# A graph network kernel: the largest score of a node's edges, found by numbering edges instead of masking with one-hots

### What does this kernel compute?

```
h = _layernorm(x, ln_gamma[l], ln_beta[l])
scores = leaky_relu(s_h[src] + s_t[dst] + s_r[edge_type])
m = segment_max(scores, src)
e = exp(scores - m[src]);  z = segment_sum(e, src);  w = e / z[src]
for _ in range(3):
    Z = segment_sum(0.85 * w * Z[dst], src) + 0.15 * h
ent = Z @ W_o[l] + x
```

### What was edited?

1. Every edge gets a number: how many earlier slots of its chunk have the same source. `NTH` = 10 numbers (0 to 9) are allowed; with a larger one the program takes `general_path`. No pair of tiles in this input has more than 9 edges of one source, so the largest number is at most 8. The numbers are made in the one-hot stage: for each half unit (4 chunks) PE multiplies the chunk's turned source one-hot with itself (`liken`, which gives 1 where two slots have the same source), adds -1 where the other slot is not earlier, ACT clips at zero (`sift`), and PE sums over the slots (`tally`). DVE copies the numbers at the end of a tile (`keep_places`).
2. In exchange ACT copies no counts any more, DVE copies all seven units' counts, and `OD` is not stored, so three stores a tile are left. The stage and the one ahead of it now run before the branch instead of in `fast_path`, and a small block after it (`most`) finds out whether a number is too large.
3. In attention DVE compares the edge's number with 0 to 9 (`hot`, 500 elements) and multiplies with its shifted score (`cells`, 10 x 2 x 50 = 1000 elements, bf16). ACT copies them so that a chunk's 20 values lie together (`arrange`). PE multiplies each chunk with its plain source one-hot (`place`, 50 matmuls of 20 columns): in PSUM every node has 10 cells per chunk and head, each filled by one edge at most. DVE takes the largest of 500 cells twice per head (`top`). The picked maximum has one bf16 part instead of three. The 40 products on ACT, the products and maxima on DVE, and the turn are gone.
4. The attention loop is unrolled by four tiles; `OST` has four buffers; SP issues `OS` one tile later than the other two.

The core of the diff for the one-hot stage (PE's body and ACT's body were loops of their own and are now stages of `skewed`):

```diff
-                    skewed(dve, NM, [(0, mark), (-2, keep)])
+                    skewed(dve, NM, [(0, mark), (-2, keep), (-3, keep_places)])
...
-                    tile_pairs(pe, body)
+                    def liken(h):
+                        def f(t, n, i):
...
+                            after(pe, copied, t, 4 * NM, 2 * (NM * n + i) + 1, True)
+                            after(pe, sifted, t, 2 * NG4, NG4 * n + g, True)
+                            nc.tensor.matmul(psQ[:, 0:m * T], identb[:, :], later[:, 0:m, :].rearrange("p c e -> p (c e)"), start=True, stop=False,
+                                             skip_group_check=True)
+                            for j in range(m):
+                                o = (8 * i + 4 * h + j) * T
+                                last = nc.tensor.matmul(psQ[:, j * T:(j + 1) * T], out8[:, n, 0, o:o + T], out8[:, n, 0, o:o + T], start=False,
+                                                        stop=(j == m - 1), skip_group_check=True)
+                            last.then_inc(likened, 1)
+                            if g > 0:
+                                tally(t, n, g - 1)
...
+                    skewed(pe, NM, [(0, turn(0)), (-1, liken(0)), (0, turn(1)), (-1, liken(1)), (0, add_counts)])
...
-                                if i % 2 == 0:
-                                    nc.scalar.activation(*keep_counts(act, t, n, i), ACT.Copy).then_inc(kept_a, 1)
...
-                            for k in range(4):
+                            after(act, likened, t, 2 * NG4, g + 1, True)
+                            after(act, tallied, t, 2 * NG4, g - 1, True)
+                            nc.scalar.activation(same8[:, g % 2, 0:m * T], psQ[:, 0:m * T], ACT.Relu, saturate=False).then_inc(sifted, 1)
...
+                            for k in range(3):
...
+                    skewed(act, NM, [(0, copy(0)), (-1, sift(0)), (0, copy(1)), (-1, sift(1)), (0, store)])
```

And for attention:

```diff
-                        skewed(pe, 1, [(1, pick_target), (-1, turn), (-1, pick_top), (1, pick_source)])
+                        def place(t, n, i):
+                            after(pe, sources_in[n % 2], t, 32, 16 * (n // 2) + 16, True)
+                            once(pe, arranged_, t, n, 1)
+                            once(pe, toped, t, n, 0)
+                            for c in range(SC):
+                                o = cell_ps[:, c // HALF, 0:HALF * HJ].rearrange("p (h c j) -> p c h j", h=H, j=NTH)
+                                last = nc.tensor.matmul(o[:, c % HALF, :, :], oss[:, n % 2, c * T:(c + 1) * T],
+                                                        moved[:, n % 2, c, :], start=True, stop=True, skip_group_check=True)
+                            last.then_inc(placed_, 1)
...
+                        skewed(pe, 1, [(1, pick), (-1, pick_top), (0, place)], NT, G)
...
+                            nc.vector.tensor_tensor(cells[:, n % 2, :, :, :], hot[:, :, :].unsqueeze(1).to_broadcast([T, H, NTH, SC]),
+                                                    shifted[:, :, :].unsqueeze(2).to_broadcast([T, H, NTH, SC]), ALU.mult).then_inc(celled, 1)
...
-                        skewed(dve, 1, [(0, scan(range(0, 2))), (-1, top), (0, scan(range(2, 6))), (-1, under),
-                                        (0, scan(range(6, NG4 - 2))), (1, get_scores), (0, scan(range(NG4 - 2, NG4))), (0, largest)])
+                        skewed(dve, 1, [(1, get_scores), (-1, under), (0, top)], NT, G)
...
-                                for j in range(4):
-                                    for h in range(H):
-                                        c = 4 * k + j
-                                        last = nc.scalar.activation(prod_a[:, a, j, h, :], ot[:, n, 1, c * T:(c + 1) * T], ACT.Copy,
-                                                                    scale=shifted[:, n, c, h:h + 1])
...
+                            nc.scalar.activation(moved[:, n % 2, :, :], cells[:, n % 2, :, :, :].rearrange("p h j c -> p c (h j)"),
+                                                 ACT.Copy).then_inc(arranged_, 1)
...
-                        skewed(act, 1, [(1, stage), (0, multiply), (-1, weights)])
+                        skewed(act, 1, [(1, stage), (1, arrange), (-1, weights)], NT, G)
```

More of the change, by code:

```diff
@@ L65, in tile_pairs, with skewed @@
     body(NT // 2, (0,))
-def skewed(eng, per, stages, tiles=NT):
+def skewed(eng, per, stages, tiles=NT, group=2):
     most, least = max(a for a, _ in stages), min(a for a, _ in stages)
-    last = (tiles - 1) // 2
-    units = (tiles - 2 * last) * per
+    last = (tiles - 1) // group
+    units = (tiles - group * last) * per
     def step(t, k, end):
@@ L79, in step @@
                 continue
-            over, kk = divmod(kk, 2 * per)
+            over, kk = divmod(kk, group * per)
             f(t + over if over else t, kk // per, kk % per)
-    for k in range(-most, 2 * per):
+    for k in range(-most, group * per):
         step(0, k, None)
@@ L85, in skewed @@
         with eng.Fori(1, last) as t:
-            for k in range(2 * per):
+            for k in range(group * per):
                 step(t, k, None)
@@ L2170, in attention @@
[L2170 to L2177 removed]
+                    sources_in = [sem(f"sources_in{i}") for i in range(2)]
@@ new lines, in attention, with once @@
+                    slots_in = [sem(f"slots_in{i}") for i in range(G)]
+                    (staged, picked, taken, s_chain, celled, arranged_, placed_, toped, topped, undered, below_, expd, setup) = map(
+                        sem, ["staged", "picked", "taken", "s_chain", "cells_made", "cells_moved", "cells_placed", "top_found", "topped",
+                              "undered", "below", "expd", "setup"])
+                    block = ctx.enter_context(nc.Block())
+                    def once(eng, sem, t, n, off):
+                        after(eng, sem, t, G, n + off, eng is not nc.vector)
@@ L2189, in _, with load @@
-                        tile_pairs(sp, body)
+                        def load(t, n, i):
+                            tile = bass.ds(t * G + n, 1)
+                            once(sp, picked, t, n, -1)
+                            sp.dma_start(otd[:, n % 2, :].bitcast(U8), onehots8[ODT, tile, :, :].rearrange("a p w -> (a p) w")
+                                         ).then_inc(targets_in[n % 2], 16)
+                            once(sp, undered, t, n, 1 - G)
+                            sp.dma_start(ots[:, n, :].bitcast(U8), onehots8[OST, tile, :, :].rearrange("a p w -> (a p) w")
+                                         ).then_inc(slots_in[n], 16)
@@ L2236, in _ @@
                         ln.step(nc.vector.tensor_scalar(shift[:, 3:4], shift[:, 2:3], 0.01, 1.0, ALU.mult, ALU.add))
+                        ln.step(nc.vector.tensor_scalar(order[:, :, :], iota1[:, 0:NTH].unsqueeze(2).to_broadcast([T, NTH, SC]), 1.0, None, ALU.subtract))
                         def get_scores(t, n, i):
-                            after(dve, picked, t, 2, n + 1)
+                            once(dve, picked, t, n, 1)
                             for b in range(2):
```

668 lines of the change are left out of this document (334 added, 334 removed).

### Where does the old version spend its time?

The page is one execution under the profiler, slowest core; times in us unless marked ns, Lnnn a source line. Parts: engine busy times, 40 slices in busy tenths (PEclk is TensorE's granted clock), DMA queues, the critical chain, the costliest instruction groups (busy, mean ns, idle before and its releaser), DMA issues. The chain is left out here.

```text
span 5296.5 us, 133785 instructions
## 1 busy us (share of the span) xinstructions
PE 3467.4 (65%) x51164; PEld 3121.4 (59%) x51179; DVE 4506.1 (85%) x5378; ACT 3303.1 (62%) x4520; POOL 160.0 (3%) x113
## 2 busy tenths in 40 slices
PE   1667587777942222688799799432225887997995
PEld 0566576664522221577799799212224776997994
DVE  4999688982148999999999999469999998998995
ACT  1999417772015656688688688245656885886883
POOL 0333200000000000000000000000000000000000
PEclk9666658888755555899899899555557998998996
DMA  1111265556403333332233233023332332332330
GB/s 34 57 54 59 98 265 217 228 231 222 155 0 119 124 117 105 106 106 98 94 112 104 94 111 105 0 97 114 122 119 94 106 111 81 112 111 84 114 113 25
DMA packets 118932, 585.26 MB, mean 111 GB/s; under 512 B 21746, under 2 KB 22770, under 8 KB 115564
## 3 DMA queue, kind: packets, MB, share of 16 engines
q1 hardware_dynamic: 104364, 501.02, 27.3%
q10 hardware_dynamic: 14400, 81.93, 3.8%
HBM read 479.37 MB, written 103.53 MB: 110 GB/s over the span
## 5 line engine op out<-in xcount | busy, mean ns | idle before, releaser
L2070 PE MATMUL f_l_spread_gps<-f__parts,f_l_spread_ot 128*128 128x128 bf16 (+1 forms) x22500 | 1193.4, 211 | 172.6 <-DMA f_l_spread_ot<-onehots 138.6
L2130 ACT ACTIVATE f_l_spread_halves<-f_l_spread_gw 128x1280 fp32r<-128x1280 f32 (+1 forms) x750 | 957.9, 1277 | 552.0 <-PE f_l_spread_aps L2081 331.5
L2070 PEld LDWEIGHTS f_l_spread_gps<-f__parts,f_l_spread_ot 128*128 128x128 fp8e4 x22500 | 1086.2, 98 | 238.2 <-DMA f_l_spread_ot<-onehots 139.6
L2081 PE MATMUL f_l_spread_aps<-f_l_spread_halves,f_l_spread_wide 128*128 128x256 f32 (+1 forms) x7500 | 1074.2, 289 | 117.1 <-DVE f_l_spread_halves L2104 116.2
L2099 DVE TENSOR_TENSOR f_l_spread_gw<-f_l_spread_gps,f__w_edge 128x1280 f32<-128x1280 f32 x750 | 1112.8, 1484 | 41.8 <-PE f_l_spread_gps L2070 41.3
L2104 DVE TENSOR_TENSOR f_l_spread_halves<-f_l_spread_gw,f_l_spread_halves 128x1280 fp32r<-128x1280 f32 (+1 forms) x750 | 1115.5, 1487 | 2.8 <-ACT f_l_spread_halves L2130 2.7
L2081 PEld LDWEIGHTS f_l_spread_aps<-f_l_spread_halves,f_l_spread_wide 128*128 128x128 f32 x7500 | 940.7, 189 | 142.8 <-issue 132.5
L2123 ACT ACTIVATE f_l_spread_wide<-f_l_spread_ot 128x1280 fp32r<-128x1280 fp8e4 x750 | 943.1, 1257 | 0.0
L2343 ACT ACTIVATE f_l_prod_a<-f_l_ot,f_l_shifted 128x128 bf16<-128x128 fp8e4 x2000 | 588.8, 386 | 381.1 <-DVE f_l_shifted L2253 381.1
L2004 ACT ACTIVATE f_out<-f_psT 128x1024 fp8e4<-128x1024 f32 (+1 forms) x350 | 306.7, 942 | 248.9 <-PE f_psT L1978 160.7
L1950 DVE TENSOR_TENSOR f_out<-iotab,f_lows 128x1024 fp8e4<-128x1024 bf16 (+1 forms) x350 | 365.4, 1102 | 6.2 <-DVE f_lows L1944 4.7
(11 more groups left out here) (261 smaller groups left out, 4148.8 us busy)
## 6 DMA issues: line engine op xcount, KB each, us to landing
f_l_spread_ot<-onehots SPq DMA_DIRECT2D x300, 800.0 KB, 4.4
f_l_ot<-onehots SPq DMA_DIRECT2D x150, 800.0 KB, 5.8
onehots<-f_out ACTq DMA_DIRECT2D x100, 800.0 KB
f_ids<-f_id_dram SPq DMA_DIRECT2D x25, 1600.0 KB, 7.2
f_near_count<-edge_counts SPq DMA_DIRECT2D x50, 800.0 KB, 4.4
attr<-in_edge_attr SPq DMA_DIRECT2D x24, 1024.0 KB, 5.4
edge_counts<-f_count SPq DMA_DIRECT2D x25, 800.0 KB, 5.6
x<-in_x SPq DMA_DIRECT2D x1, 768.0 KB
```

The lines of the kernel that those rows point to most:

```text
L2070: last = nc.tensor.matmul(gps[:, (NS * n + i) % 2, j, 0:F], ot[:, n, 0, c * T:(c + 1) * T], table[:, c // BCH, part, :], start=(part == 0) ...
L2081: last = nc.tensor.matmul(aps[:, n, 0:2 * GW], wide[:, (NS * n + i) % 2, j, :], halves[:, (NS * n + i) % 2, j, :, :].rearrange("p k w -> p ...
L2130: nc.scalar.activation(halves[:, b, :, 0, :], gw[:, i, :, :], ACT.Copy).then_inc(high, 1)
```

### How long did it take before?

| | |
|---|---|
| median of three runs | 5301.42 us (5301.09 to 5317.44) |
| profiled execution | 5298.21 us, its span 5296.5 us |
| DVE, PE, ACT busy | 85%, 65%, 62% of the span |
| one-hot stage | 762 to 1219 us of the span |
| attention block of layer 0 | 1609 to 2134 us |
| attention block of layer 1 | 3494 to 4018 us |

### What was predicted before the run?

DVE was taken to bound attention, and ACT, with DVE close behind, the one-hot stage. From 5298.2 us, -631 for attention, +213 for the one-hot stage and +5 for `most`, together -413, gave 4885 us; range 4740 to 5030.

### What happened to the run time?

Change in run time: -9.3%.

The changed kernel takes 4813.68 us (median of four runs, 4809.53 to 4819.16) where the kernel before takes 5305.43 (5301.09 to 5317.44): a ratio of 0.907, 95% interval 0.9052 to 0.9089. The forecast was 4885, in a range of 4740 to 5030; the likeliest case was put at 4810 to 4970, and the result lies at its lower edge. The profiled execution has a span of 4807.8 us, 488.7 less than before.

A forecast was written before the change was run, and what follows sets the result against it.

The forecast's parts named there:

- the likeliest case: Whole kernel: attention and one-hot stage each set by the predicted circle of waits; 4810 to 4970 us, chance 0.60.
- DVE-bound attention, and what goes: Attention: DVE bounds its 525 us a layer; DVE's work except scores and last subtraction goes, and ACT's 40 products.
- The attention ring: Attention: scores, cells, `arrange`, exponential, table and source picks wait on each other in a circle, 7.85 us a tile.
- PE 6.0 and DMA 7.18 a tile: Attention: PE's four sets of 50 matmuls take 6.0 us a tile, the three DMA transfers 7.18.
- the DMA-bound rival: Attention: if stepped reading costs ACT little, transfers at 7.18 us decide; 193 us a layer, kernel 4852; chance 0.12.
- The layer: Attention: 9.5 us to first picks, 24 tiles at 7.85, 11.4 for the last; 209 us a layer, now 525.
- The one-hot ring: One-hot stage: sift, likening, tally, counts, turn and copy wait on each other in a circle, 3.71 us a full unit.
- The rival in which the stage overlaps better: One-hot stage: ACT's sum alone holds, 545 us, +88, kernel 4760; chance 0.15.
- The stores: One-hot stage: issuing costs ACT 0.96 us a store, 2.9 for the three left in a tile.
- The clock: One-hot stage: mean clock taken as 0.86 as before, 28% of the time at the lower level, adding 1.2 us a tile.
- 5 for `most`: Small block `most`: a maximum, a matmul and six short steps, between 0 and 10 us, taken as +5.

The follow-up runs named there:

- experiment 5: Changed kernel with ACT staging the table for attention's source picks one tile earlier, ahead of the arranging; 4762.87 us, ratio to before 0.8975.
- experiment 3: Changed kernel with the fourth store of a tile (plain target one-hots, which nothing reads) put back on ACT's queue; 4855.73 us, ratio to before 0.9146.
- experiment 4: Changed kernel without likening, sift and tally, all numbers zero, so the output is not the reference's; 4695.93 us, ratio to before 0.8838.
- experiment 9: Changed kernel with attention's loop over groups of four tiles written out, same work and order; 4838.00 us, ratio to before 0.9115.

### Why was the prediction right, and where it was off?

- **DVE-bound attention, and what goes.** Right: with the products and maxima gone, 525 us became 197, and DVE is no longer what a tile waits for.
- **The attention ring.** Right as a mechanism: predicted and seen, the picks wait for the table (27.2 us in layer 0), and staging it earlier took 22 us a layer away. Its size was 6.93, not 7.85. `arrange` was taken at 2.54 us by the `arranged` row and took 2.20; the exponential takes 0.18 of ACT's queue, not 0.39; the cells' chain 2.7, not 2.95. The Trainium skill (SBUF — State Buffer, Specifications (TRN2), Cachelines) has it that an access that crosses to a new 16-byte line pays a penalty; the plain copy at 1.04 us beside 2.20 agrees.
- **PE 6.0 and DMA 7.18 a tile.** Both too high, and hidden behind the ring. The 7.18 was the time between two first picks at the start of a layer, read as if only three transfers had moved in it. There six are issued back to back into free buffers, and at the 419 GB/s of 1615 to 1622 us 3.0 MB move in 7.18 us, where three tiles are 2.46 MB. When the transfers are waited for (experiment 5, 426 GB/s from 1860 to 1914 us), three take 5.77. So the DMA-bound rival was priced wrongly, at 4852: its floor lies below the ring.
- **The layer.** Predicted 9.5 + 188.4 + 11.4. Seen 7.7 to the end of the first picks, 176.6 for 24 tiles, 12.0 behind. 24 x 6.93 would be 166; PE's stops in the first eight tiles cost the other 10. No step of the prediction had them.
- **The one-hot ring.** Right: the waits are the ones named, and a unit takes 3.54 us where 3.71 was predicted. The rival in which the stage overlaps better, 545 us, did not hold.
- **The stores.** 0.96 a store, 2.9 for three, was 3.84 us divided by four, and the 3.84 runs on to ACT's next copy; the row itself gives 3.22 for the issuing. From the first store to the next copy three stores take 2.1 and 2.5 us in turn, 0.6 less than predicted: 15 us. The fourth costs 1.3 us more of issuing (experiment 3), so the price is not one per store either.
- **The clock.** The term that missed most. 1.2 us a tile were added since 28% of the time before was at the lower level. It was 0.99. The fall before came behind the pause of the four stores; PE was idle for 3.23 us there. The forecast took away a store, added work to PE, and kept the clock: a fourth store put back (experiment 3) and the numbering left out (experiment 4) each bring it down to 0.92. 30 us.
- The sum of these: 4 x 0.17 for the ring, 0.6 for the stores and 1.2 for the clock are 2.5 us a tile; 24.4 were measured against 26.8. By the table the stage is off by 57 us; with 24 in attention and 5 for `most`, less the 11 that stand elsewhere in the table, it is the 75 us between 4885 and the profiled execution's 4809.5. Nearly all terms were taken too dear. In attention the missing stops, 10 us a layer, hid part of the 22 us by which 24 tiles of the ring were too long; that much of the nearness is luck.

### What carries over to other kernels?

When three engines hand work round in a circle, write the ring down with the durations of its rows and look for a link that need not be in it; here three such moves, on PE, ACT and SP, gave a further 127 us. A term for an overhead (a queue's issues, a low clock) that was measured in one pause must be asked again when the change shortens that pause.

### What was not expected of the hardware?

- In code run once PE stops after about each 127 pairs of weight load and matmul, for 0.3 to 3.1 us in experiment 9. The Trainium skill (Runtime: NRT & Kernel Launch, Instruction fetch mechanics) says that instructions are fetched in blocks of 256 and that the cost of crossing a block is mostly hidden; 127 pairs are 254 instructions and a packet of the instruction queue is 16 KB here (0.64 MB in 39), so the spacing agrees, but hidden it is not: a layer took 214 us instead of 196 with the loop written out.
- The DMA engines were busy for 0.95 of a stretch (1880 to 1900.8 us, 350 GB/s) and still moved a fifth more when asked (5.77 us a tile instead of 6.93, at 426 GB/s). A share of 0.95 was no bound.
- In experiment 4 layer 1's attention took 226 us instead of 197, with stops of PE through the whole block, though its attention code is the changed kernel's and runs in the loop. The instruction queue landed 33 packets in that block (3200 to 3426 us, the line below) and 15 in layer 0's of the same execution. That points to instructions being loaded again that had been run before, so first-time code is not the only case of these stops. Why it happened is open; it hides some 30 us of that kernel's gain.

```profile
q8 instruction: 33, 0.54, 1.0%
```
